# A two-layer graph network on one core: who converts the counts in the first hop's long segments, and how VectorE adds a group's sums

**Trace summary.** How to read it: one execution, slowest core, us unless ns; L and a number is a source line. 1 busy time by engine, 2 the same in 40 slices (tenths; PEclk the granted TensorE clock), 3 DMA queues, 4 the chain that set the end, 5 groups by cost and what they waited for, 6 DMA issues and landing times.

```text
span 9937.9 us, 125640 instructions
## 1 busy us (share of the span) xinstructions
PE 5524.2 (56%) x39252; PEld 4364.7 (44%) x39253; DVE 4060.4 (41%) x9268; ACT 2703.4 (27%) x3084; POOL 6327.4 (64%) x6293
## 2 busy tenths in 40 slices
PE   4566655555555666666500000039407687769999
PEld 2444443434434444444300000039307575559998
DVE  3655544444444655555540000014203355535555
ACT  1222222222222222222100000026204342246766
POOL 2777777777777777777787777778777777000000
PEclk9756555555555566655555555569758787779999
DMA  5777411111111111111111000026204342246655
GB/s 169 255 247 248 158 36 35 36 35 35 36 35 35 36 35 34 36 35 34 41 39 42 0 0 0 0 64 174 73 0 132 106 119 70 86 124 183 191 183 168
DMA packets 658793, 836.21 MB, mean 84 GB/s; under 512 B 295468, under 2 KB 521160, under 8 KB 657872
## 3 DMA queue, kind: packets, MB, share of 16 engines
q1 hardware_dynamic: 430816, 721.24, 23.2%
q0 software_dynamic: 200800, 103.24, 5.8%
q10 hardware_dynamic: 27018, 9.90, 0.4%
HBM read 604.47 MB, written 229.32 MB: 84 GB/s over the span
## 4 chain that ended last, share of the span: by engine, by line
POOL 58%; issue 19%; PE 16%; DVE 3%; SPq 2%; DMA 1%; ACT 0%; DVEq 0%; POOLq 0%; ACTq 0%
POOL arena L761 29%; POOL counts L775 29%; PE bank L1088 8%; PE compared L1088 4%; PE sums L1088 2%; DVE added L1451 2%; SPq L656 1%; SPq L657 1%; DMA digits<-H 1%; DVE arena L1446 1%; PE bank L979 0%; PE bank L990 0%; SPq L555 0%; PE bank L987 0%; DVE H L1451 0%
## 5 line engine op out<-in xcount | busy, mean ns | idle before, releaser
L775 POOL DMA_INDIRECT counts<-weight,cell x3125 | 3293.7, 1054 | 953.5 <-issue 953.5
L761 POOL DMA_INDIRECT arena<-node_rows,idx x3125 | 2998.0, 959 | 1090.6 <-issue 952.2
L891 ACT ACTIVATE arena<-arena 128x1792 bf16<-128x1792 uint8 x864 | 1462.8, 1696 | 2957.6 <-DMA arena<-counts 2314.3
L1088 PE MATMUL compared<-arena 128*128 (+1 forms) x6944 | 1191.0, 255 | 1932.0 <-DVE arena L1446 1891.5
L1446 DVE CAST arena<-arena 128x1792 bf16<-128x1792 uint8 x854 | 934.0, 1100 | 2829.9 <-DMA arena<-counts 2278.0
L1088 PE MATMUL bank<-arena 128*128 (+1 forms) x13888 | 1523.5, 256 | 0.0
L1088 PEld LDWEIGHTS compared<-arena 128*128 128x128 bf16 x6944 | 647.5, 101 | 1964.7 <-issue 1870.6
L1088 PEld LDWEIGHTS bank<-arena 128*128 128x128 bf16 x13888 | 1253.2, 102 | 10.7
L857 ACT ACTIVATE H<-bank 128x512 bf16<-128x512 f32 x500 | 253.3, 507 | 3339.6 <-DVE bank L1356 3339.4
L1356 DVE TENSOR_TENSOR bank<-bank,arena 128x512 f32<-128x512 f32 x500 | 293.6, 587 | 1800.0 <-DMA arena<-node_rows,idx 1459.9
L1044 PE MATMUL bank<-b2e,ones_b 3*128 3x512 bf16 x500 | 249.1, 498 | 1072.2 <-DVE H L1366 1072.2
(11 more groups left out here) (223 smaller groups left out, 4908.8 us busy)
## 6 DMA issues: line engine op xcount, KB each, us to landing
arena<-counts SPq DMA_DIRECT2D x1736, 224.0 KB
counts<-X SPq DMA_DIRECT2D x124, 1568.0 KB
arena<-in_edge_attr SPq DMA_DIRECT2D x125, 448.0 KB
arena<-node_rows,idx POOLq DMA_INDIRECT x3125, 2.5
counts<-weight,cell POOLq DMA_INDIRECT x3125
arena<-hop_parts SPq DMA_DIRECT2D x248, 48.0 KB, 1.8
hop_parts<-OH ACTq DMA_DIRECT2D x14, 672.0 KB, 4.4
digits<-H SPq DMA_DIRECT2D x12, 781.2 KB
```

The costliest lines, as they stand in the source:

```text
L761: e.indirect_dma_start(out=rows[:, q, k, :], out_offset=None, in_=node_rows, in_offset=bass.IndirectOffsetOnAxis(ap=idx[:, q, k:k + 1], ax ...
L775: e.indirect_dma_start(out=put_to, out_offset=bass.IndirectOffsetOnAxis(ap=cell[:, t:t + 1], axis=0), in_=weight[:, t:t + 1], in_offset=No ...
L891: nc.scalar.activation(ring[:, a, :, :], raw[:, a, :, :], ACT.Copy).then_inc(s_conv[a], 1)
L1088: mm = nc.tensor.matmul(o, ring[:, a, b, :], moving, start=False, stop=False)
```

**Old kernel.**

| | us |
|---|---|
| median of the runs | 9923.74 |
| profiled execution, its own time | 9939.66 |
| its span | 9937.9 |
| PE busy | 5524.2 (56%) |
| POOL busy | 6327.4 (64%) |
| DVE busy | 4060.4 (41%) |
| ACT busy | 2703.4 (27%) |

**Task.**

```python
deg = segment_sum(ones_like(col), col)          # loops included
edge_weight = deg_inv_sqrt[row] * deg_inv_sqrt[col]
h = x
for _ in range(2):
    msgs = edge_weight[:, None] * h[col]
    h = segment_sum(msgs, row)
out = h @ W.T + b
x = layernorm(x + out)
```

**Modification.** Segments 0 to 2 (all rows below 96) get `range(RING)` as the places that ScalarE converts, and VectorE's conversions are left out there. From segment 3 on the two share as before. In segments 1 to 7 VectorE's seven reductions write into `group_sums`, and one add of 128 x 896 follows, as segment 8 had it already. The buffer `added` and its semaphore go.

```diff
+    ALONE = 3
...
-            for a in (1, 3):
+            for a in range(RING):
                 e.sem_inc(s_conv[a], 1)
...
-                    convert_counts(0, seg, ig, 0, rounds_of(0, seg))
+                    convert_counts(0, seg, ig, 0, rounds_of(0, seg), range(RING) if seg < ALONE else (1, 3))
...
-            for s_of, n in ((s_lk, BIAS), (s_rest, BIAS), (s_low, BIAS), (s_msg, BIAS), (s_eq, 2), *((s_conv[a], 1) for a in (0, 2))):
+            for s_of, n in ((s_lk, BIAS), (s_rest, BIAS), (s_low, BIAS), (s_msg, BIAS), (s_eq, 2)):
...
-            added_banks = 0
             for seg in range(NS):
                 for ig in range(IG):
-                    convert_counts(0, seg, ig, 0, rounds_of(0, seg))
+                    if seg >= ALONE:
+                        convert_counts(0, seg, ig, 0, rounds_of(0, seg))
                     for j in range(len(hop_bank)):
-                        if seg == 0:
-                            take_bank(0, seg, ig, j, node_sums(ig, j))
-                            continue
-                        if added_banks >= 2:
-                            e.wait_ge(s_added2, added_banks - 1)
-                        taken = take_bank(0, seg, ig, j, added[:, j % 2, :, :])
-                        e.wait_ge(s_taken, taken)
-                        nc.vector.tensor_tensor(node_sums(ig, j), node_sums(ig, j), added[:, j % 2, :, :], ALU.add)\
-                            .then_inc(s_added2, 1)
-                        added_banks += 1
-            e.wait_ge(s_added2, added_banks)
+                        taken = take_bank(0, seg, ig, j, node_sums(ig, j) if seg == 0 else
+                                          group_sums[:, 2 * j:2 * j + 2, :])
+                    e.wait_ge(s_taken, taken)
+                    if seg > 0:
+                        link(nc.vector.tensor_tensor(H[:, nodes(ig), :], H[:, nodes(ig), :], group_sums[:, :, :], ALU.add))
```

More of the change, by code:

```diff
@@ L240, in gnn_two_layers @@
         assert HOME_FIRST[-1] == RB
-        added = sb("added", [P, 2, 2, D])
         dst_g = OH_all[:, :, :].rearrange("p k e -> p (k e)").bitcast(i32)
@@ L340, in gnn_two_layers @@
         s_taken = sem("banks_taken")
-        s_added2 = sem("banks_added")
         s_rows = [[sem(f"rows_gathered{q}_{s}") for s in range(S)] for q in range(2)]
```

**Forecast.** GpSimd's scatters were taken to bound the kernel until 7898 us, the segments' own speed from then on. Gains of 115 + 8 + 0 + 2 = 125 us from 9923.7 give 9799 us, range 9750 to 9865 (also given as 9862).

**Effect.** Run time went down by 1.2%.

The changed kernel takes 9800.25 us (median of three runs, 9798.42 to 9802.84) for 9923.74 before: 0.9877 of it, 95% interval 0.9855 to 0.9899, 123.5 us less. The forecast was 9799. The profiled execution after has a span of 9796.5 us. That is 141.4 less than the one before, which stood 16 us above its median. The 16 us lie ahead of the change: the scatter behind which segment 0 may start is the same in both, the 1276th from the end, and the two programs do the same up to there.

A forecast was written before the change was run, and what follows sets the result against it.

The forecast's parts named there:

- Two regimes, with 7898 us as the border: First hop: GpSimd's scatters of rows below 96 set the end until 7898 us, the segments' own speed afterwards.
- 0.47 us of scatter per VectorE conversion, nothing for ScalarE's: Segments 0 and 1: VectorE's conversions cost the scatters 79.9 and 52.3 us, 0.476 and 0.467 each; ScalarE's cost nothing.
- The long add costs the scatters nothing: Segments 1 and 2: no loss laid on adds; at worst segment 2's rows 8 us later, hidden behind ScalarE's 20 us.
- The prediction's sign of being right: Profile after: 625 and 275 scatters in about 797 and 351 us, none above 1.1 us beside segments 0 to 2.
- ScalarE's pace, 1.587 us plus 1.6 per group: Segments 0 to 2: a block each 1.587 us plus 1.6 us waiting; groups of 52.4 and 27.0 us in segments 1 and 2.
- The single add: 0 in segments 4 to 7, 8 in segment 3, 2 behind: Short groups: conversions start 1.07 us sooner, taken as 0, 8 and 2 us (segment 8's first group) of gain.
- this step: Up to segment 2's last first reduction: 7975.9 us instead of 8091.00, a gain of 115 us, bounds 59 to 136.
- A: Segments 0 and 1: load traffic or any engine's memory reads slow the scatters; gain 9 us, 9915 us; chance 0.05.
- B: Segments 0 to 2: TensorE granted 1.2 GHz throughout, 2.21 us a block, a loss at 10061 us; chance 0.03.
- D: Segments 1 and 2: ScalarE's loop or late loads make 1.85 us a block; gain 26 + 10, 9888 us; chance 0.07.
- C: Short groups also give back 1.07 us and part of the slow clock: 180 us or more, 9740 us; chance 0.08.
- the two large terms: Segments 0 to 2: scatters freed of VectorE's conversions, segment 2's rows at 7766.0 us; ScalarE converting each 1.587 us.

The follow-up runs named there:

- the add alone: Kernel before the change with only the single long add per group, conversions shared as before: 9916.62 us, ratio 0.999.
- shared again: The changed kernel with ScalarE alone only in segments 0 and 1, segment 2's conversions split with VectorE: 9799.07 us, ratio 0.9874.
- the reversed roles: The changed kernel with VectorE converting all four buffers below row 96 and ScalarE none: 10082.86 us, ratio 1.0157.
- ScalarE alone throughout: The changed kernel with ScalarE as the only converter in segments 3 to 7 too: 9702.97 us, ratio 0.9774.
- the narrow kernel: The changed kernel with one-row matmuls of zeros added into opened banks in segments 3 to 7: 9825.97 us, ratio 0.99.

**Why the prediction was right.**

- *Two regimes, with 7898 us as the border.* Held: without segments 0 and 1's scatters sped up (the add alone) the time moves by 10 us only, and segment 2's own conversions (shared again) don't matter.
- *0.47 us of scatter per VectorE conversion, nothing for ScalarE's.* Held: 80.4 and 50.8 us came back for 79.9 and 52.3, and the reversed roles gave 0.50 each, with the loads unchanged. The price rests on two counts and a reversal, so I call it shown. It is a mean, though, and not what each conversion takes. In the earlier trace rows the conversion ends at 6645.73 and the scatter that began inside it at 6646.57, 0.84 us later. In the two stretches of segments 0 and 1 before, all 101 scatters that began inside a conversion of the usual 1.09 us ended 0.83 to 0.86 us behind its end. Some 110 that began up to 0.5 us ahead of one ended 0.11 to 0.13 us behind its end, like the one below of the kernel before. Those that began earlier were not held by it:

```profile
6642.26 1.28 POOL L775 DMA_INDIRECT counts<-weight,cell  x1 [0.30 <-issue]
...
6642.33 1.09 DVE L1446 CAST arena<-arena 128x1792 bf16<-128x1792 uint8 x1 [1.22 <-PE sums L1088]
```

  So the price depends on where in the scatter the conversion begins; 0.47 and 0.50 are the means of these kernels.
- *The long add costs the scatters nothing.* Not quite. Some scatters that meet one are stretched:

```profile
7458.76 0.97 POOL L775 DMA_INDIRECT counts<-weight,cell  x1 [0.30 <-issue]
7460.03 1.58 POOL L775 DMA_INDIRECT counts<-weight,cell  x1 [0.31 <-issue]
...
7459.67 1.09 DVE L1476 TENSOR_TENSOR H<-H,group_sums 128x896 f32<-128x896 f32 x1
```

  It is 0.6 us at most where no conversion follows. In segment 1 it is seen at four of the seven adds, about 1.6 us of the stretch; in segment 2 at all seven. The prediction's sign of being right, no scatter above 1.1 us beside segments 0 to 2, failed at ten places, all of them such adds. The Trainium skill (SBUF — State Buffer, SBUF: two separate sides) says that a VectorE operation with two SBUF inputs and a GpSimd operation that reads SBUF lock each other out for the whole instruction, whichever is first; the scatter's `weight` and `cell` lie in SBUF. The trace agrees where the scatter begins inside the add: this one ends at 7461.61, 0.85 us behind the add's end. For the conversions it does not agree where the scatter is first, as in the rows of 6642 above: the conversion keeps its 1.09 us and the scatter is held. As forecast, the loss is hidden, since ScalarE is later than the rows.
- *ScalarE's pace, 1.587 us plus 1.6 per group.* The pace held to the third digit over 31 conversions; the waiting per group was mis-sized: 53.2 - 50.8 = 2.4 us in segment 1 (1.85 for the first block and 0.54 for the second, where 1.2 and 0.4 were reckoned) and 27.3 - 25.4 = 1.9 in segment 2, for 1.6. Over six distances in segment 1 and seven in segment 2 that is the 7 us by which this step brought less than forecast (107.9 for 115).
- *The single add: 0 in segments 4 to 7, 8 in segment 3, 2 behind.* It was 4.1 for 2 and 12.2 for 8. The reason, that the low clock takes back what VectorE saves, is seen in the group above and in the run of the add alone, where nothing else changed and the distance stayed at 13.65. The limit of it is seen in ScalarE alone throughout: with the first block at 6.7 and at 5.8 us the distance is the same, at 3.8 it is 10.6. Why it comes out so equal at 6.7 and 5.8 is not shown.
- *The rivals.* A (GpSimd isn't relieved) is refuted by the stretches and by the roles turned round. B (the low clock) did not come: in segment 0, while ScalarE sets the pace, the granted clock is 0.96 (length, PE, PEld, DVE, ACT, POOL, PEclk, DMA share, GB/s):

```profile
6603.20:7160.00 556.80, 477.98 (x4802) 395.59 (x4802) 23.41 (x49) 534.53 (x336) 423.59 (x438) 0.96 0.53 139
```

  But the argument against it, that being busy all the time brings the fast clock back, does not carry by itself: in the narrow kernel TensorE was busy all the time at 0.75. For D the waiting per group was indeed longer, but no pause stood between conversions with a landed load. No segment from 2 on waited for scatters. C's 170 or more did not come, since the short groups gave 4 us.
- The misses have opposite signs, 7 us less gain in the first term and 4 + 2 + 1 us more in the others, so the 125.2 of the profiled executions is nearer to the forecast's 125 than its terms are. That closeness is luck. The mechanism of the two large terms, scatters and ScalarE's pace, is shown; why segment 3 gained more than VectorE's time is open. (The prediction gives its range once up to 9865 and once up to 9862; the result lies in both.)

**What to carry to other kernels.**

Where an engine off the critical path shares something with the one on it, the busy share tells nothing: VectorE was 41% busy and its conversions held GpSimd's scatters up by 0.47 us each on the mean, read off by the count of conversions per stretch. Moving work to a slower engine pays when it is done sooner than the thing waited for came before. Compute both times, that of the slower engine and that of the thing waited for: here they were 7787 and 7766, the later of them counts, and it was still well ahead of the old 7898. And when a saving ahead of a pause doesn't come through, look at the clock on either side of it before adding to it.

**What I had not expected.**

A TensorE that is busy 100% by the profile with matmuls of one row is granted 0.75 of its clock, and with 128 rows 0.93, in the same places of the same kernel. The gain of ScalarE alone in the short groups (97 us over the changed kernel) was four fifths of that of the whole change, although it takes VectorE's help away from a stretch in which nothing else seemed to bound it.
